# Earlier slot weights, a front by tiles, scales spread by a column, and one tile's v on ScalarE

### Which function is being tuned?

```python
x = x + scan_attention(condition(x, ...), ...)
# a prompt pool, then a shared expert and the best two of eight routed ones
h = prompt_pool(x, ...)
x = x + sum(w_e * swiglu(h, ew1[e], ew2[e], ew3[e]) for e in top_2) + swiglu(h, sw1, sw2, sw3)

def activation_quant(x):
    scale = 127.0 / jnp.clip(jnp.max(jnp.abs(x), axis=-1, keepdims=True), EPS_Q)
    return jnp.clip(jnp.round(x * scale), -128, 127) / scale
def bitlinear(x, w, g):
    return jnp.einsum('btc,oc->bto', activation_quant(rmsnorm(x, g)), weight_quant(w))
# an adapter of the batch's profile, then attention of 16 heads of 16, causal
h = layernorm_of_adapter(x, profile_ids, ...)
q, k, v = (bitlinear(h, w, g) for w, g in ((wq, gq), (wk, gk), (wv, gv)))
y = softmax(causal(q @ k.T / 4)) @ v
x = x + bitlinear(y, wo, go)
# a linear layer of the batch's category, rounded to float8, one more linear layer
x = x + quantize_e4m3(x @ W[cat_ids] + b) @ quantize_e4m3(weight).T + bias
```

### Which lines change?

The weights of the first two slots are asked for right behind the late experts' weights, at the first shared tile. In the first adapter, `picked`, `whole_x`, `bottle` and `deviations` go tile by tile. The diagonals are gone: `spread` multiplies a broadcast column of the scales (128 x 1, read 128 times as the stationary operand) with the identity, once for each block of 128 tokens. The second tile's v is scaled by ScalarE, and the ones beside v are written ahead of VectorE's wait for v.

```diff
                     for e in range(5, EXPERTS):
                         sp.dma_start(expert_w[:, e, DOWN:], dram["expert_w"][e][:, DOWN:]).then_inc(late_expert_in.sem, 16)
+                    for p in (0, 1):
+                        expert = sp.value_load(slot_expert[0:1, p:p + 1])
+                        for which in (0, 1):
+                            slot_weights_of(expert, p, which)
...
-            for p in (0, 1):
-                expert = sp.value_load(slot_expert[0:1, p:p + 1])
-                for which in (0, 1):
-                    slot_weights_of(expert, p, which)
             sp.wait_ge(scattered[0].sem, scattered[0].at(2, 0))
...
+                s = streams[1]
+                act.wait_ge(pe_v.sem, pe_v.at(t, 1, 1))
+                for k in range(NS):
+                    step(0, a(s.v_rows[:, k, :, 0:HD], s.token_banks(2)[:, k, :].rearrange("p (h d) -> p h d", h=NH),
+                              ACT.Identity, bias=col("zero"), scale=s.sm(232 + k, 1)), v_late if k == NS - 1 else None)
...
             def last_stage():
-                bottle(0)
-                deviations(0)
+                for u in (0, 1):
+                    bottle(0, (u,))
+                    deviations(0, (u,))
...
-            def diagonals(t, s, at, last):
-                for k in range(NS):
-                    end = k == NS - 1
-                    step(0, v.tensor_scalar(s.row_diag[:, k, :], w["ident"][:, :], s.sm(at + k, 1), None, ALU.mult),
-                         last if end else None, wait=end)
...
                 for u, s in enumerate(streams):
-                    step(0, v.tensor_scalar(s.sm(216, NS), s.sm(224, NS), qk_scale[:, 0:1], None, ALU.mult))
-                    diagonals(t, s, 216, diag_ready)
+                    step(0, v.tensor_scalar(s.sm(216, NS), s.sm(224, NS), qk_scale[:, 0:1], None, ALU.mult), diag_ready)
...
                 for u, s in enumerate(streams):
-                    dve.wait_ge(pe_scale.sem, pe_scale.at(t, 1, u))
-                    diagonals(t, s, 228, diag_ready)
                     dve.wait_ge(pe_q.sem, pe_q.at(t, 1, u))
...
             def last_stage():
-                picked(0)
-                whole_x(0)
-                for u, s in enumerate(streams):
-                    adapter_stats(0, u, s)
-                    adapter_norm(0, u, s)
+                picked(0, (0,))
+                whole_x(0, (0,))
+                picked(0, (1,))
+                adapter_stats(0, 0, streams[0])
+                whole_x(0, (1,))
+                adapter_norm(0, 0, streams[0])
+                adapter_stats(0, 1, streams[1])
+                adapter_norm(0, 1, streams[1])
...
+            def spread(s, at):
+
+                for k in range(NS):
+                    ins = mm(s.bank(2)[:, k * P:(k + 1) * P], s.sm(at + k, 1).broadcast_to([P, P]), w["ident"][:, :],
+                             start=True, stop=True)
+                ins.then_inc(pe_scale.sem, 1)
...
-                        if g < 2:
-                            pe.wait_ge(diag_ready.sem, diag_ready.at(t, g + 1, u))
-                            mm(s.bank(2), w["ones"][:, 0:1].broadcast_to([P, P]), s.row_diag.rearrange("p s q -> p (s q)"),
-                               start=True, stop=True).then_inc(pe_scale.sem, 1)
+                        if g == 0:
+                            pe.wait_ge(diag_ready.sem, diag_ready.at(t, 1, u))
+                            spread(s, 216)
+                        if g == 1:
+                            pe.wait_ge(quant_asked.sem, quant_asked.at(t, 1, u))
+                            spread(s, 228)
...
-                    pe.wait_ge(diag_ready.sem, diag_ready.at(t, 3, u))
-                    mm(s.bank(2), w["ones"][:, 0:1].broadcast_to([P, P]), s.row_diag.rearrange("p s q -> p (s q)"),
-                       start=True, stop=True).then_inc(pe_scale.sem, 1)
+                    pe.wait_ge(diag_ready.sem, diag_ready.at(t, 2, u))
+                    spread(s, 236)
```

More of the change, by code:

```diff
@@ L79 @@
 SLOT_STEPS, ORDER_STEPS = 20, 24
-CHAIN = {"dve_1": 254, "act_1": 56, "dve_3": 312, "act_3": 180}
+CHAIN = {"dve_1": 254, "act_1": 56, "dve_3": 258, "act_3": 186}
 PAIRS = TILES // 2
@@ L91, in __init__, with of @@
         self.sem, self.per_tile, self.before, self.given = sem, per_tile, before, 0
+    def of(self, t):
+        return self.before + t + 1
     def at(self, t, k, u=None):
@@ L225, in __init__ @@
                 self.v_rows = unit(19, 3)[:, 0:NS * NH * VW].rearrange("p (s h d) -> p s h d", s=NS, h=NH)
-                self.row_diag = unit(21).rearrange("p (s q) -> p s q", s=NS)
                 self.qk_scale_b = unit(3)
@@ L483, in adaln_attention_ffn @@
         pe_scale = signal("pe_scale", 3)
-        diag_ready = signal("diag_ready", 3)
+        diag_ready = signal("diag_ready", 2)
         scale_ready = signal("scale_ready", 3)
@@ L491, in adaln_attention_ffn @@
         v_ready = further(ynorm_ready, TILES, 1)
+        v_late = further(rms_ready, TILES, 1)
+        ones_ready = further(pe_rms_rows, TILES, 1)
         pe_logits = signal("pe_logits", NM)
@@ L545, in period @@
         def period(sig):
-            return TILES * sig.per_tile if sig in by_tile else sig.per_tile if sig in once else 2 * sig.per_tile
-        by_tile = [picked_sum, x2_whole, adapt_stats, adapt_std, adapt_ready, rms_in, xb_ready, bottle_ready, quant_asked,
-                   quant_scaled, int_ready, int_t, diag_ready, scale_ready, q_ready, k_ready, v_ready, row_max, probs_ready,
+            return PAIRS if sig in by_pair else TILES * sig.per_tile if sig in by_tile else sig.per_tile if sig in once else 2 * sig.per_tile
+        by_pair = [v_ready, v_late]
+        by_tile = [ones_ready, picked_sum, x2_whole, adapt_stats, adapt_std, adapt_ready, rms_in, xb_ready, bottle_ready, quant_asked,
+                   quant_scaled, int_ready, int_t, diag_ready, scale_ready, q_ready, k_ready, row_max, probs_ready,
                    *probs_t, heads_t_ready, heads_ready, x3_ready, cat_ready, f8_ready, half_ready, out_ready]
@@ L627, in _, with slot_rows_of, slot_weights_of @@
             sp.wait_ge(slots_zeroed.sem, 16)
+            def slot_rows_of(n, p):
+                sp.dma_start(slot_rows[:, p, :], slot_in_dram[bass.ds(n, 1)].rearrange("a p d -> (a p) d")) \
+                    .then_inc(slot_rows_in[p].sem, 16)
+            def slot_weights_of(expert, p, which):
+                at = which * DC * FF
+                sp.dma_start(slot_w[p][which].rearrange("p c n -> p (c n)"),
+                             dram["expert_w"][bass.ds(expert, 1)][:, :, at:at + DC * FF].rearrange("a p n -> (a p) n")) \
+                    .then_inc(slot_w_in[p][which].sem, 16)
             for j in (0, 1, 2):
@@ L946, in slot_out_of, with bottle @@
                     .then_inc(slot_stored[q].sem, 16)
-            def bottle(t):
-                for u, s in enumerate(streams):
+            def bottle(t, which=(0, 1)):
+                for u in which:
+                    s = streams[u]
                     act.wait_ge(x2_whole.sem, x2_whole.at(t, 1, u))
@@ L959, in bottle, with deviations @@
                                   bias=s.adapt_bd[:, b:b + 1]), bottle_ready if b else None)
-            def deviations(t):
-                for u, s in enumerate(streams):
+            def deviations(t, which=(0, 1)):
+                for u in which:
+                    s = streams[u]
                     act.wait_ge(adapt_stats.sem, adapt_stats.at(t, 1, u))
@@ L1609, in picked, with whole_x @@
                                      picked_sum if end else None, wait=end)
-            def whole_x(t):
-                for u, s in enumerate(streams):
+            def whole_x(t, which=(0, 1)):
+                for u in which:
+                    s = streams[u]
                     dve.wait_ge(pe_picked_t.sem, pe_picked_t.at(t, 1, u))
@@ L1720, in attention @@
                 for u, s in enumerate(streams):
[L1721 to L1727, removed]
+                    step(0, v.memset(s.v_rows[:, :, :, HD:VW], 1.0), ones_ready)
+                s = streams[0]
+                dve.wait_ge(pe_v.sem, pe_v.at(t, 1, 0))
+                for k in range(NS):
+                    end = k == NS - 1
+                    step(0, v.tensor_scalar(s.v_rows[:, k, :, 0:HD],
+                                            s.token_banks(2)[:, k, :].rearrange("p (h d) -> p h d", h=NH),
+                                            s.sm(232 + k, 1), None, ALU.mult), v_ready if end else None, wait=end)
                 def maxima(m, u, s):
@@ L1787, in y_integers @@
                 for u, s in enumerate(streams):
-                    step(0, v.tensor_scalar(s.sm(236, NS), s.sm(236, NS), w_scale[:, 3:4], None, ALU.mult))
-                    diagonals(t, s, 236, diag_ready)
+                    step(0, v.tensor_scalar(s.sm(236, NS), s.sm(236, NS), w_scale[:, 3:4], None, ALU.mult), diag_ready)
             def x3_sum(t, u, s):
@@ L2229, in logits @@
```

(4 more changed lines are left out.)

### What did one profiled run look like?

How to read it: one execution, slowest core, us unless ns; L and a number is a source line. 1 busy time by engine, 2 the same in 40 slices (tenths; PEclk the granted TensorE clock), 3 DMA queues, 4 the chain that set the end, 5 groups by cost and what they waited for, 6 DMA issues and landing times. The chain is left out here.

```text
span 1264.3 us, 17304 instructions
## 1 busy us (share of the span) xinstructions
PE 999.6 (79%) x6048; PEld 670.9 (53%) x6063; DVE 766.2 (61%) x1464; ACT 483.3 (38%) x823; POOL 70.1 (6%) x77
## 2 busy tenths in 40 slices
PE   3997695789986867899699999996358968368965
PEld 1683232364851323554399999974226746136743
DVE  5674999552936995353132332224886877977875
ACT  1313776132035772411011111111356774346772
POOL 0000000000000000007100000016200000000000
PEclk9998777889988787899799999997687999578987
DMA  7000000115030000205477777756500000200000
GB/s 253 1 1 1 1 0 1 43 58 200 1 117 0 1 0 1 83 25 204 136 235 240 233 241 235 243 187 211 133 1 1 2 1 1 66 1 2 2 1 33
DMA packets 49920, 101.01 MB, mean 80 GB/s; under 512 B 9889, under 2 KB 30274, under 8 KB 49346
## 3 DMA queue, kind: packets, MB, share of 16 engines
q1 hardware_dynamic: 40450, 83.03, 21.0%
q0 software_dynamic: 3792, 12.06, 2.7%
q10 hardware_dynamic: 5616, 5.11, 1.2%
HBM read 78.28 MB, written 21.89 MB: 79 GB/s over the span
## 5 line engine op out<-in xcount | busy, mean ns | idle before, releaser
L1875 PE MATMUL psum<-arena,w_in 128*128 128x128 f32 (+2 forms) x712 | 128.7, 340 | 14.3 <-DVE arena L1380 13.6
L1875 PEld LDWEIGHTS psum<-arena,w_in 128*128 128x128 f32 (+1 forms) x712 | 93.1, 202 | 47.1 <-issue 26.4
L1585 DVE SCALAR_TENSOR_TENSOR arena<-arena,psum 128x512 f32<-128x512 f32 x39 | 26.8, 687 | 130.9 <-ACT arena L935 130.9
L1875 PE MATMUL psum<-expert_w,arena 128*128 x312 | 73.9, 380 | 0.9 <-ACT arena L943 0.9
L943 ACT ACTIVATE arena<-psum 128x256 f32<-128x256 f32 x39 | 14.9, 383 | 123.2 <-PE psum L1875 123.2
L1875 PEld LDWEIGHTS psum<-expert_w,arena 128*128 128x128 f32 x312 | 56.3, 191 | 7.2 <-issue 1.3
L1875 PE MATMUL psum<-expert_w 128*128 128x256 f32 (+1 forms) x168 | 47.1, 435 | 9.5 <-DVE expert_w L1615 5.8
L935 ACT ACTIVATE arena<-psum 128x512 f32<-128x512 f32 x39 | 23.3, 597 | 77.5 <-PE psum L1875 77.5
L1306 DVE SCALAR_TENSOR_TENSOR arena<-zpad_a,vecs,arena 128x512 f32<-128x512 f32 (+1 forms) x54 | 37.2, 739 | 19.6 <-ACT zpad_a L845 19.6
L1875 PEld LDWEIGHTS psum<-expert_w 128*128 128x128 f32 x168 | 32.6, 197 | 21.4 <-issue 8.4
L1733 DVE TENSOR_REDUCE small_a<-psum 128x4 f32<-128x1024 f32 (+1 forms) x24 | 29.4, 1224 | 22.0 <-PE psum L2239 21.8
(11 more groups left out here) (561 smaller groups left out, 2209.2 us busy)
## 6 DMA issues: line engine op xcount, KB each, us to landing
w_in<-in_expert_w SPq DMA_DIRECT2D x40, 512.0 KB, 4.3
zpad_a<-in_expert_w SPq DMA_DIRECT2D x20, 512.0 KB, 3.7
zpad_b<-in_expert_w SPq DMA_DIRECT2D x20, 512.0 KB, 4.7
slot_in_scratch<-expert_w SPq DMA_DIRECT2D x1, 5120.0 KB, 18.7
arena<-slot_in_scratch SPq DMA_DIRECT2D x40, 128.0 KB, 3.9
slot_out_scratch<-arena ACTq DMA_DIRECT2D x39, 128.0 KB, 2.9
expert_w<-in_expert_w POOLq DMA_DIRECT2D x4, 512.0 KB, 8.5
expert_w<-in_expert_w SPq DMA_DIRECT2D x4, 512.0 KB, 5.6
```

Source lines behind the costliest of these rows:

```text
L1585: v.scalar_tensor_tensor(slot_h[q], slot_h[q], 1.0, psum[:, q, :], ALU.add, ALU.mult) \
L1875: ins = mm(dst, lhs, rhs, start=k == 0, stop=k == len(pairs) - 1)
```

### How long did it take before?

| | before |
|---|---|
| median time | 1261.69 us |
| the profiled execution | 1266.18 us, span 1264.3 us |
| PE busy | 999.6 us (79%) |
| DVE busy | 766.2 us (61%) |
| ACT busy | 483.3 us (38%) |
| mean granted TensorE clock | 0.882 |
| PE's wait for the first slot's rows (L2123) | 11.0 us, once |
| PE's waits for DVE's q product (L2195 <- L1711) | 16.1 us, 2 times |

### Did it help?

New time over old: 0.9867, so faster.

The changed kernel takes 1243.64 us (median of 4 runs, 1241.65 to 1246.97), the kernel before beside it 1261.68 us (1257.67 to 1261.74): a ratio of 0.9867, with a 95% interval of 0.9838 to 0.9896. The forecast was 1248.3 us, from 1243.5 to 1254.

The account below looks back on a forecast made before the run. No single engine was taken to bound the kernel where the change acts, but three waits in series; 5 + 2.5 + 6.4 + 0.5 = 14.4 us, less about 1 for the lower clock, gave 1248.3 us, between 1243.5 and 1254.

Parts of the forecast that it names:

- The start of the expert slots: Where TensorE idles 10.95 us for the first rows: asked for right after the store, they land near 618, 5 us saved.
- The first front: First adapter by tiles: first matmul about 4 us earlier, second tile's matmuls unchanged, its statistics some 2.5 us earlier.
- The quantizing stretches: VectorE's diagonals (0.87 us a tile) and late ones in each of two attentions: 3.2 us each, 6.4 in all.
- The first set of diagonals: In each attention, the first pair of diagonals lies on VectorE's path: 1.8 us saved.
- The second set: Second pair of diagonals in each attention: only the first tile's counts, then TensorE's turning and spreading bind; about 1 us.
- The ones beside v: In each attention, the ones written ahead give 0.4 us.
- The spread at an even price: Eight records instead of two: 1.16 us at the higher clock against 2.08 for the old at the lower; counted even.
- The feared way to slower: Spread's weight loads unhidden at the lower clock, second x later: 1.6 us on twelve spreads, 19 us, about 1266 us.
- The scales of the last output: At the last output, doing without the diagonals for its scales gives perhaps 0.5 us.
- One microsecond taken off: About 1 us deducted from the 14.4 us sum for matmuls falling to the lower clock after the new gaps.

### Why was the prediction right in direction and too small?

The main cause of the measured gain is that two pieces of work no longer stand in front of an engine that others wait for: the request for 2 MB of weights in front of the first expert slot's rows, and VectorE's diagonals in front of its products. Two profiled executions, one of each kernel, are compared between the same instructions. From the end of the shared expert's third tile, just ahead of the expert slots, the kernel before took 652.16 us to its end and the changed one 633.51: 18.7 us less. With the weights asked for late again alone, the wait for the first slot's rows and the step to the second slot took 18.40 us instead of 10.93, so the early request is worth 7.5 us by these two executions; with the diagonals back alone, the quantizing and output stretches took 7.1 us more. Together they are 14.6 of the 18.7 us.

The forecast was a gain of 14.4 us, less 1 for the lower clock. Step by step:

- **The start of the expert slots: 5 us forecast, 7.2 between the two profiled executions.** The forecast was that the rows, no longer behind 2 MB of weights, could be asked for right after the store of x and would land 4 us later. The mechanism was right, the size too small. TensorE started 2.97 us after the rows were asked for, and its wait fell by 6.1 us, from 10.95 to 4.83. About half of that, 3.0 us, is SyncE's own time: it asked for the rows 0.44 us after the store instead of 3.40, since it had no weights to ask for first. The other 3.2 us is the shorter time from asking to TensorE's start, 2.97 us instead of 6.13. The last 1.1 us, which the forecast didn't count, came with the clock: the second slot followed the first after 6.10 us instead of 7.22, at a mean granted clock of 0.72 instead of 0.58. This part isn't regular: in two more executions with the same slot code and the same wait of 4.8 us, the second slot came after 6.88 and 6.89 us, at 0.61. Over all executions (three with the late weights in front of the rows, 18.17 to 18.40 us for the wait and the step; four with the early ones, 10.92 to 11.70) the gain is 6.5 to 7.5 us. With the rows asked for ahead of the late weights, the rows came as early, but the weights were then waited for, and 3.3 us were lost. The Trainium skill's page "DMA: Bandwidth & Descriptors", section "Queues, rings and completion order", states that each DMA engine takes the descriptors of a ring in order. The traces agree: the same rows on the same queue took 6.13 us behind 2 MB of weights and 2.97 us without them.

- **The first front (from the summed slot outputs to the second tile's normalization), done tile by tile: 2.5 us forecast, 1.4 between the two profiled executions, 1.5 with the old front put back alone,** and 1.0 to 2.4 over all eight executions. This is the step that failed on its price. The forecast said that the second tile's matmuls would start when they did, and that its statistics would gain by not standing behind the first tile's normalization. The matmuls did start about as before (15.1 us after the first tile's turning began, before 15.8), but VectorE now held x back until the first tile's statistics were done, TensorE waited 3.26 us, and then ran the eight matmuls in 3.78 us, at a granted clock of 0.50, where they took 1.89 at 1.00 right behind other matmuls. Its next sixteen took 3.21 us, where sixteen of that shape took 1.95 in the first tile. VectorE, free earlier as forecast, waited 3.53 us for them before the statistics. So part of the gain was given back at the lower clock. The length of the wait alone doesn't decide it: the first tile's eight matmuls took 3.78 us behind a wait of 5.45 us before, and again behind one of 1.37 us now. The Trainium skill's page "TensorE: Matmul & The Clock Gate", section "What's actually happening", states that the clock has two levels, 1.2 and 2.4 GHz, set by how busy the engine has lately been. The trace agrees on the levels: 3.78 us is twice 1.89.

- **The quantizing stretches (from the first query product on VectorE to the first row maxima, once for each attention): 6.4 us forecast, 3.1 + 3.3 = 6.4 between the two profiled executions**, with its parts not all as forecast. The first set of diagonals gave 1.8 us in each attention, as said (from the query product to the k product 11.83 became 10.01 us). The second set gave more than the first tile's 0.9 us: the scaling of both tiles' queries moved up, by 1.8 us in all, and 0.3 to 0.6 us of that went into the wait until TensorE had turned and spread both tiles; this leaves 1.2 to 1.5, against about 1 forecast. The ones beside v, forecast at 0.4, gave nothing: 9.92 us from the scaling of k to the row maxima became 9.88, since the write of ones took 0.11 us and ran beside the first scaling of v. Two misses cancelled, so the agreement of the sum is in part luck. And it holds for this execution: in three of the five executions without diagonals the first attention's v matmuls ran at the lower clock (eight in 1.91 us instead of 1.04), and the first stretch gave 1.9 us instead of 3.1.

- **The spread at an even price:** right. At the first place eight records took 2.08 us, as long as the old product with its two. The feared way to slower, in which the eight weight loads of a spread add 1.6 us each time, didn't come.

- **The scales of the last output: 0.5 us forecast, 0.7 measured**, and 0.5 with the diagonals back alone.

- **One microsecond taken off for matmuls that fall to the lower clock after the new gaps:** such losses came, in the front and, in three executions, at v, and are counted there. But the clock's largest effect was a gain that the forecast didn't have. The first attention loop, whose matmuls are the same in both kernels, took 87.4 us instead of 90.3: near its start TensorE ran for about 6.7 us at a granted clock of 0.50 instead of 13.5. This is shown as a fact of the kernels, not explained: a second execution of the unchanged kernel had 90.3 again, and none of the four parts of the change, put back alone, brought it back (87.4 with the late weights, 87.4 with the diagonals, 88.0 with the old front, 87.9 with v on VectorE). Which of them together decide it stays open. It is 2.9 of the 18.7 us, and that it came is luck as far as the forecast goes.

Taken together, the net forecast of 13.4 us missed 2.2 us at the slots, 2.9 in the loop and 0.2 at the end, gave 1.1 too much to the front, and took 1 off that wasn't lost over and above this; with 0.1 in the rest it was 5.3 us too small against the 18.7 of the two profiled executions. Against the medians, which differ by 18.0 us, it was 4.6 too small; the rest is the program's own scatter, as the part up to the third shared tile took 604.0 to 612.2 us in eight executions. The measured 1243.64 us lies just inside the lower end of the range, 1243.5.

### What carries over to other kernels?

A small transfer that an engine waits for is to be asked for ahead of large ones in its queue, and the large ones well before they are needed; turning their order alone gave back 4.1 of 7.5 us here, and half of what the early request saved in the wait was the issuing engine's own time. A scale for each column can be spread over the partitions by multiplying its column, broadcast as the stationary operand, with the identity, which takes the building of diagonals off a busy vector engine; on the matmul engine it took 2.08 us here, as before. Where run times wander, compare stretches between the same instructions, not whole times: with the rows ahead of the late weights, a loss of 3.3 us was plain in two stretches and invisible in the time of a single run. And compare more than two traces: two stretches with the same code came out in two lengths, 0.8 and 1.2 us apart, at different granted clocks.

### What did the runs show of the hardware that wasn't expected?

Some stretches repeat to hundredths of a microsecond: from the second slot to the last shared tile's down product all eight traces show 227.72 or 227.73 us. The two traces of the kernel before agree to 0.01 us from the third shared tile to the end, though single stretches within differ by up to 0.4 us. What scatters most is the stretch up to the third shared tile, by 8.2 us.

A loop of unchanged matmuls took 90.3 us in both traces of the kernel before, with the granted clock at 0.50 for 13.5 us near its start, and 87.4 to 88.0 us in the six others, with some 6.7 us there; which of them it was followed the kernel, not the execution. And where a pause of 3.26 us came in front of eight matmuls, they took 3.78 us instead of 1.89, so that the wait cost more than its own length.
